# Units in pairs on four banks, heads on the partition halves, and group 0's decay numbers sent straight to their operands

**Profile.** How to read it: one execution, slowest core, us unless ns; L and a number is a source line. 1 busy time by engine, 2 the same in 40 slices (tenths; PEclk the granted TensorE clock), 3 DMA queues, 4 the chain that set the end, 5 groups by cost and what they waited for, 6 DMA issues and landing times.

```text
span 1117.7 us, 26106 instructions; the slowest of 8 cores (1107.7 to 1117.7 us)
## 1 busy us (share of the span) xinstructions
PE 876.7 (78%) x10458; PEld 444.8 (40%) x10458; DVE 822.8 (74%) x1281; ACT 743.7 (67%) x1286; POOL 575.1 (51%) x487
## 2 busy tenths in 40 slices
PE   2516676776675589989988998898799889987976
PEld 2302221222211245445544555454355545444643
DVE  2363999999996568766876787787678668765765
ACT  1027787788752658856875886787568768854455
POOL 0001777778887037726742872675167438703123
PEclk9997888889987689999999999999899999997999
DMA  8003544555551553025103402510250043015111
GB/s 267 0 1 48 61 59 65 70 75 76 69 73 18 179 105 65 3 62 107 30 6 96 95 5 54 113 33 3 67 112 18 29 95 75 3 52 105 27 24 30
DMA packets 115553, 69.13 MB, mean 62 GB/s; under 512 B 91161, under 2 KB 96065, under 8 KB 114408
## 3 DMA queue, kind: packets, MB, share of 16 engines
q1 hardware_dynamic: 110920, 64.10, 29.7%
q0 software_dynamic: 4512, 3.36, 1.3%
HBM read 22.62 MB, written 4.44 MB: 24 GB/s over the span
## 4 chain that ended last, share of the span: by engine, by line
PE 34%; DVE 17%; POOL 15%; ACT 14%; issue 13%; DMA 5%; SPq 1%; POOLq 0%; ACTq 0%; DVEq 0%
POOL Z L1594 11%; PE bank L870 8%; PE bank L904 5%; PE bank L956 3%; PE bank L884 3%; PE bank L986 2%; PE bank L974 2%; DMA decays_kept<-extra 2%; DMA SS<-decays_kept 1%; DVE O L2104 1%; ACT bank L1383 1%; PE bank L828 1%; PE bank L997 1%; DVE XP L1940 1%; ACT bank L1490 1%
## 5 line engine op out<-in xcount | busy, mean ns | idle before, releaser
L1874 DVE TENSOR_TENSOR_SCAN Z<-SS,bank 128x512 f32<-128x512 f32 x128 | 154.2, 1206 | 0.0
L1594 POOL TENSOR_TENSOR Z<-Z,folded_weights 128x512 f32<-128x512 f32 x96 | 127.3, 1332 | 48.9 <-DVE Z L1874 48.9
L870 PE MATMUL bank<-folded_weights,work 128*64 128x128 f32 x1856 | 135.2, 293 | 5.6 <-ACT bank L1383 3.3
L1320 ACT ACTIVATE SS<-extra,small 128x504 f32<-128x504 f32 x128 | 90.3, 714 | 52.3 <-DVE Z L1874 49.2
L870 PEld LDWEIGHTS bank<-folded_weights,work 128*64 128x64 f32 x1856 | 108.5, 145 | 36.5 <-issue 32.4
L1648 POOL TENSOR_TENSOR SQ<-SQ,folded_weights 128x512 f32<-128x512 f32 x68 | 85.8, 1271 | 69.8 <-DVE SQ L2215 68.8
L2031 DVE SCALAR_TENSOR_TENSOR work<-SQ,bank 64x512 f32<-64x512 f32 x116 | 79.5, 685 | 46.7 <-ACT SQ L1415 45.2
L1654 POOL TENSOR_TENSOR SQ<-O,SQ 128x512 f32<-128x512 f32 x74 | 97.0, 1314 | 23.6 <-ACT O L1499 22.4
L333 POOL DMA_DIRECT2D decays_kept<-extra x45 | 30.1, 674 | 133.7 <-ACT extra L1373 119.7
L956 PE MATMUL bank<-SQ,work 128*32 128x64 f32 x3200 | 94.0, 223 | 0.3
L756 PE MATMUL bank<-SS,channel_groups 128*128 128x512 f32 x128 | 77.8, 696 | 20.6 <-DVE Z L1874 18.5
(11 more groups left out here) (323 smaller groups left out, 2040.5 us busy)
## 6 DMA issues: line engine op xcount, KB each, us to landing
work<-XP SPq DMA_DIRECT2D x116, 134.0 KB, 2.5
extra<-SQ SPq DMA_DIRECT2D x32, 256.0 KB, 4.8
extra<-work SPq DMA_DIRECT2D x32, 256.0 KB, 5.2
Y<-Y SPq DMA_DIRECT2D x28, 256.0 KB, 4.1
block_weights<-callw SPq DMA_DIRECT2D x8, 735.0 KB, 4.4
decays_kept<-extra POOLq DMA_DIRECT2D x39, 64.0 KB, 3.0
work<-decays_kept SPq DMA_DIRECT2D x88, 24.0 KB
SS<-dec_rhs SPq DMA_DIRECT2D x2, 1024.0 KB, 6.9
```

The lines of the kernel that those rows point to most:

```text
L870: last = mm(bank[3][64 * b:64 * b + 64, 128 * j:128 * j + 128], XS[(k // 2) % 2][b][:, PADL * q + at:PADL * q + at + L], w, start=False, s ...
L1320: A(dA[te % 3][:, :, 1:L], dt_wide[te // 2 % 4].rearrange("p (s l) -> p s l", l=L)[:, :, 1:L], ACT.Exp, scale=negA[:, te % S1:te % S1 + 1] ...
L1594: g.tensor_tensor(hc[t_ % 11], hs[t_ % 4], c_rep[k % 2][t_ % 2], ALU.mult).then_inc(sg("s1_hc"), 1)
L1874: v.tensor_tensor_scan(hs[t_ % 4], decay1[t_ % 3], weighed(t_), 0.0, ALU.mult, ALU.add).then_inc(sg("s1_h"), 1)
```

**Timings so far.**

- time of three runs: 1120.41, 1120.99, 1122.82 us; median 1120.99
- span of the profiled execution, slowest core: 1117.7 us (all cores 1107.7 to 1117.7)
- TensorE matmul busy: 876.7 us, 78%
- TensorE weight load busy: 444.8 us, 40%
- VectorE busy: 822.8 us, 74%
- ScalarE busy: 743.7 us, 67%
- GpSimd busy: 575.1 us, 51%
- mean granted TensorE clock, die 0 and die 1: 0.932, 0.929

**Task.**

```python
x = x + L0(gn(x)); x = x + L1(gn(x))         # two other stages, not touched by the change
x = x + L2(gn(x)); x = x + L3(gn(x))         # two rounds each, along columns and then along rows: 8 block calls

def mamba2(x, Win, Wconv, bconv, dt_bias, A_log, D, gn_w, Wout):     # sequences of 64 tokens, 64 channels
    z, xBC, dt = split(x @ Win)               # 128, 160 and 8 columns
    xBC = silu(causal_conv(xBC, Wconv, bconv))
    xh, Bm, Cm = split(xBC)                   # 8 heads of 16, two states of 16
    dt = softplus(dt + dt_bias); A = -exp(A_log)
    y = ssd(xh, dt, A, Bm, Cm) + reversed(ssd of the reversed sequence) + D * xh
    return rmsnorm(y * silu(z), gn_w) @ Wout

def ssd(xh, dt, A, Bm, Cm):
    cum = cumsum(dt * A)
    scores = (Cm @ Bm.T) * exp(cum[l] - cum[s]) * dt[s]      # 64 x 64 for each head and sequence, l >= s
    return scores @ xh
```

**Modification.** A unit's tile now has the two heads of a pair on the partition halves, and both sequences with four head pairs along the columns. Decays use four PSUM banks (0, 1, 2, 7) and units go in pairs. The z, square-sum and output matmuls work on one sequence each, on a partition half or on half of the rows. The scores are needed on both halves: for group 0 VectorE writes four pieces, for the others a transfer copies them (`spread_scores`). Group 0's decay numbers go from SBUF to the operands without DRAM, part by part. The z tanh goes to SBUF, the order of the head is changed, and constant matmuls are added ahead of the projections and around the scores of group 0. Constants and weights are laid out to match.

```diff
-        MM = [SQ[:, 2048 + 512 * i:2560 + 512 * i] for i in range(3)]
-        DK = [SQ[:, 3584:4096], O[:, 2048:2560], O[:, 2560:3072]]
+        MM = [SQ[:, 2048 + 512 * i:2560 + 512 * i] for i in range(3)] + [SQ[:, 1536:2048]]
+        DK = [SQ[:, 3584:4096], O[:, 2048:2560], O[:, 2560:3072], sb("decays3", BANK)]
+        DECAYS = [bank[i] for i in (0, 1, 2, 7)]
...
+        def first_rows(eng, c, k, name, part):
+            at = 32 * k + 6 + 8 * part
+            eng.dma_start(LHS[k][0][at:at + 8, :], SPLIT[name][part][0:32, :]).then_inc(sg(FIRST_OF[k]), 16)
+        def first_cols(eng, c, k, name, part, done, heads=range(2)):
+            for hh in heads:
+                at = 32 * k + 3 * hh + part
+                place, cols = RHS[k][0][at:at + 1, :], SPLIT[name][part][hh:32:2, :]
...
+                eng.dma_start(place, cols).then_inc(sg(done), 16)
...
                 rows_of_x(0)
-                keep_decays(sp, "M", c)
-                sp.wait_ge(sg("decay_frames"), 128)
-                sp.wait_ge(sg("stored_M"), (c + 1) * 48)
-                decay_rows(sp, 0, 0, "M")
...
+                for part, step in enumerate(STEPS):
+                    sp.wait_ge(sg(f"{step}_M"), c + 1)
+                    first_rows(sp, c, 0, "M", part)
+                    if c != OWN_CALL:
+                        first_cols(sp, c, 0, "M", part, "first_distance", (0,))
...
+                if groups > 1:
+                    keep_decays(sp, "M", c)
...
+                def spread_scores(g):
...
+                    for b in range(NB):
+                        for hh in range(2):
+                            sp.dma_start(GM[g % 2][64 * hh:64 * hh + 64, BANK * b:BANK * b + BANK],
+                                         GM_OF_B[64 * b:64 * b + 64, :]).then_inc(sg(f"gm_spread{g % 2}"), 16)
...
                 for i in range(min(4, 2 * groups) if c != OWN_CALL else 0):
                     z(i)
                 if c == OWN_CALL:
                     keep_clock(22, 0)
+                else:
+                    keep_clock(8, 6)
...
-                                last = mm(bank[3][64 * b:64 * b + 64, 128 * j:128 * j + 128],
-                                          XS[(k // 2) % 2][b][:, PADL * q + at:PADL * q + at + L], w, start=False,
-                                          stop=(at == 1), tile_position=(0, 64 * b), skip_group_check=True)
+                                for hh in range(2):
+                                    h, to = slice(64 * hh, 64 * hh + 64), 128 * j + 64 * b
+                                    last = mm(bank[3][h, to:to + 64],
+                                              XS[(k // 2) % 2][b][:, PADL * q + at:PADL * q + at + L], w[:, h],
+                                              start=False, stop=(at == 1), tile_position=(0, 64 * hh),
+                                              skip_group_check=True)
...
-                    return mm(bank[u % 3], LHS[k][r][:, 2 * a:2 * a + 128], cols, start=(k == 0), stop=(k == 1),
-                              skip_group_check=True)
+                    for hh in range(2):
+                        last = mm(DECAYS[u % 4][64 * hh:64 * hh + 64, :], pair_rows(LHS[k][r], u % 8, hh), cols, start=(k == 0),
+                                  stop=(k == 1), tile_position=(0, 64 * hh), skip_group_check=True)
+                    return last
...
-                    for hd in range(2):
-                        last = mm(bank[out_bank(g, groups)], wog[hd], Z2[:, TOK * hd + BANK * g:TOK * hd + BANK * g + BANK],
-                                  start=(hd == 0), stop=(hd == 1))
+                    for b in range(NB):
+                        last = of_sequence(bank[out_bank(g, groups)], b, wog, Z2[:, TOK * b + BANK * g:TOK * b + BANK * g + BANK])
...
-                keep_clock(12 if c == OWN_CALL else 4, 2)
+                    keep_clock(3, 0)
                 scores(0)
+                if c != OWN_CALL:
+                    keep_clock(4, 0)
...
-                for tau in range(FIRST, units + 2):
-                    if 0 <= tau + 3 < units:
-                        distance(tau + 3)
-                    if 0 <= tau + 2 < units:
-                        decay_logs(tau + 2)
-                    if 0 <= tau - 1 < units:
-                        y(tau - 1)
+                for tau in range(-4, units + 4, 2):
+                    for u in (tau + 4, tau + 5):
+                        if u < units:
+                            distance(u)
+                    if tau == -2:
+                        for i in range(6, 2 * groups):
+                            z(i)
+                    for u in (tau + 2, tau + 3):
+                        if 0 <= u < units:
+                            decay_logs(u)
+                    for u in (tau - 2, tau - 1):
+                        if 0 <= u < units:
+                            y(u)
...
+                    if g == 0:
+                        for b in range(NB):
+                            for hh in range(2):
+                                of, to = slice(64 * b, 64 * b + 64), slice(64 * hh, 64 * hh + 64)
+                                last = v.tensor_tensor(grid(GM[0][to, BANK * b:BANK * b + BANK]), grid(bank[6][of, :]),
+                                                       C("diag2")[of].unsqueeze(1).broadcast_to([64, 8, L]), ALU.mult)
```

More of the change, by code:

```diff
@@ L263, in folded @@
             wbc = [FW[:, 256 + 128 * t:384 + 128 * t] for t in range(2)]
-            wog = [FW[:, 512 + 128 * h:640 + 128 * h] for h in range(2)]
+            wog = FW[:, 512:576]
             return wx, wbc, wog, FW[:, 768:1280], small[:, 56 + c % 2:57 + c % 2]
@@ L352, in own_cols @@
[L352 to L358, removed]
-                    sg(done or f"{PARTS_OF[k]}{g % 2}"), 16)
+            rows = kept[NAMES.index(name), g].rearrange("j (r x) n -> (j r) (x n)", x=4)
@@ new lines, in first_parts, with parts_until @@
+        def first_parts(eng, c, k):
+            own = c >= OWN_CALL
+            eng.wait_ge(sg(FIRST_OF[k]), 48 * ((2 * (c + 1) + own, c + 1)[k]))
+            if k == 1 or c != OWN_CALL:
+                eng.wait_ge(sg(FIRST_BY_POOL[k]), 48 * ((c + 1 - own, 2 * (c + 1))[k]))
+        def parts_until(k, c, g):
+            count = 0
+            for c_ in range(c + 1):
+                for g_ in range(2 - g % 2, shape_of(c_)[0] if c_ < c else g + 1, 2):
+                    count += 3
+            return 16 * count
@@ L606, in call @@
                     rows_of_x(g)
+                    if c != OWN_CALL:
+                        spread_scores(g - 1)
                     rows_of_decay(g)
+                if groups > 1 and c != OWN_CALL:
+                    spread_scores(groups - 1)
                 if c + 2 < 8:
@@ L910, in distance @@
                     if u == 0:
-                        for name, count in z_copies(c, 2 * groups):
+                        for name, count in z_copies(c, min(4, 2 * groups)):
                             pe.wait_ge(sg(name), count)
[L913 to L920, removed]
+                        first_parts(pe, c, 0)
+                    elif u % 8 == 0:
+                        pe.wait_ge(sg(f"distance_parts{r}"), parts_until(0, c, u // 8))
+                    if u in (1, 2) and groups > 1:
+                        pe.wait_ge(sg("normed"), c * NCHUNK + u + 2)
+                    if u >= 4 and multiplied_by_dve(u - 4, units):
+                        pe.wait_ge(sg("multiplied"), by_now(multiplied_until, c, u - 4))
+                    if u >= 4 and not multiplied_by_dve(u - 4, units):
+                        pe.wait_ge(sg("exponent_kept"), by_now(exponents_until, c, u - 4))
                     decay_matmul(u, 0).then_inc(sg("distances"), 1)
@@ L1015, in call @@
                 project_x(0, 1)
-                for i in range(4, 2 * groups if c != OWN_CALL else 0):
+                for i in range(4, min(6, 2 * groups) if c != OWN_CALL else 0):
                     z(i)
@@ L1033, in stream_x_and_bc @@
                             project_x(k, half)
-                    g = every(tau, 8, -3, groups)
-                    if g is not None and g > 0:
+                    g = bc_at(tau, 4, groups)
+                    if g is not None:
                         scores(g)
@@ L1169, in call @@
                     if tau == units - 4 and groups > 1:
                         project_out(late)
-                    if tau == units - 3 and groups > 1:
-                        sum_squares(late)
-                    if tau >= units:
-                        sum_half(tau - units)
-                        out_half(tau - units)
-                    g = every(tau, 8, 15, groups)
-                    if g is not None and g < groups - 2:
-                        sum_squares(g)
-                    g = every(tau, 8, 16, groups)
@@ L1180, in call @@
-                    if g is not None and g < groups - 2:
-                        project_out(g)
-                    stream_x_and_bc(tau)
```

(28 more changed lines are left out.)

491 lines of the change are left out of this document (284 added, 207 removed).

**Predicted.** TensorE was taken as the bound mid-call, a chain of waits at the head. Savings of 2.5 + 3.8 + 1.6 = 7.9 us in six full calls, about 47 us, 43 kept, gave 1078 us, range 1048 to 1106.

**Outcome.** The edit cost 5.6% of the run time.

The changed kernel takes 1181.03 us, median of four runs (1180.33 to 1190.48), where the kernel before takes 1120.7 us (1116.62 to 1122.82). The ratio is 1.0557, 95% interval 1.051 to 1.0605: 5.6% slower. The profiled execution spans 1179.2 us on the slowest core. In some executions of any of these kernels the cores of one die show a lower granted clock and the time is some per cent longer; the ratios in this document leave those out.

The account below looks back on a forecast made before the run.

Parts of the forecast that it names:

- Waits between engines in the new order eat some of it.: Whole kernel: of about 47 us summed saving, new waits between engines take some, so 43 us is kept.
- TensorE is the bound, so 3.8 us less matmul time is 3.8 us less a call: Full calls: output projections and late sum of squares on partition halves run side by side, saving 3.8 us of TensorE each call.
- Four decay banks and units in pairs should lose fewer waits: Block calls: four decay banks and units in pairs lose fewer waits; no size given.
- Neutral: the decay matmuls and the x projection: Split decay matmuls should overlap; x projection's twice as many 64-column matmuls take 1.15 us per 32, against about 1.0 now.
- The head: Call's head: direct transfers cut about 4.5 us before the first distance, four score products return 2.1; 2.5 us a call kept.
- The tail: Call's end: the four successive pieces, the first 1.13 us, are halved and give back about 1.6 us.
- The strongest way to the slower side: Split matmuls do not overlap; 64 decay matmuls add 14 us a call, about 1125 us; slower overall had chance 0.10.

**Why the prediction was wrong.**

The change was forecast to bring 1078 us and took 1181.03 us, 5.6% more than the kernel before. The main cause is that the new layout and the order of work around it add waits: TensorE, idle for 2.6 us between the first and the last y (the multiplication by x) of a full call before, is idle for 12.8 us after, and the first y comes 4.1 us later. 45 us of the loss are this, 7.5 us in each of six full calls; the other 19.5 us are call 6. Most of the 7.5 us comes with the layout and not with the pairs: with pairs and the fourth decay bank taken back, and the layout, the head order and the early B and C work kept, a full call still took 107.6 us (at least 105 with two added table loads taken off), for 108.1 with them and 100.6 in the kernel before.

**"Waits between engines in the new order eat some of it."** This step failed, and it is the largest. The sum came to 47 us of saving and 43 were kept, so all new waits were priced at 4 us. TensorE's idle time between the first and the last y rose by 10.2 us a full call, 61 us in six, which is more than the whole saving that was forecast.

**Call 6, a step that the prediction did not have.** The sum was made over six full calls alone. The change also moved the B and C work of call 6 five slots earlier (group 1: three; a slot is one step of the loop over units), through a helper that both loops share. Call 6 went from 84.2 to 103.7 us. Every kernel with only those slots put back in call 6, whatever else it changed in the full calls, had it at 84.4 to 88.1 us (six kernels), and one that left them early had it at 103.3. This is shown and it is a third of the loss.

**"TensorE is the bound, so 3.8 us less matmul time is 3.8 us less a call".** This step failed. The size of the saving was nearly right for the output projections: one takes 1.08 us for 1.91. The late sum of squares saved nothing: its halved matmuls ran at the lower clock level, behind y's wait, and took the same 1.98 us as before in the call that was read. TensorE's busy time between the first and the last y fell by 5.1 us, but that fall goes with the pairs: with the same layout unit by unit (three kernels) it was busy for 59.6 to 64.5 us a full call there, for 60.7 in the kernel before. The bound was read from the kernel before and held to be that of the kernel after. With the waits that the change adds, TensorE's time alone no longer sets the length. The Trainium skill says in "TensorEngine Tiling (Array Packing)", section "PSUM Bottleneck", that tiling speeds up TensorE but not the evacuation of PSUM, which may become the bottleneck after a fourfold speedup. The traces agree in part: distances and logarithms wait for VectorE and ScalarE, though no engine but TensorE is above 74% in that stretch (VectorE 47.84 and ScalarE 49.81 of 67.7 us).

**"Four decay banks and units in pairs should lose fewer waits".** This failed too, though the diff showed the reason. There are eight banks and all were in use, so a fourth decay bank took the one of the square sums and outputs, and these went onto y's two. y then waited for the scaling of the output, 7.7 us a full call. In the kernel before, moving those sums and outputs onto y's banks, with the later slots that go with it, brought 1195.26 us, 12.7 us more a full call. In the changed kernel, moving them to the bank of the scores won 2.0 us a full call, about 12 us: new waits ahead of the sums and outputs themselves (29.5 us in the run) and longer ones ahead of distances and logarithms (45.2 us for 26.7) took the rest. The bank of the scores is a shared one too, so what the sharing costs by itself lies open. Pairs are not the fault: taken away, with the shared banks kept, a full call went from 108.1 to 118.3 us; taken away with the fourth bank, it stayed at 107.6. The Trainium skill asks in "Perfetto Trace Analysis", section "Matmul Optimizations", that all eight PSUM banks be used; here all eight were in use before and after, and what counted was which work shared one.

**"Neutral: the decay matmuls and the x projection".** For TensorE this was right. The x projection's 64 matmuls of 64 columns take 2.08 us for 2 x 1.02 us of 16 wider ones each, and the decay halves overlap (19.0 us of TensorE in a full call for all of them, for 20.6 before). What the prediction did not price is the operand on the other side: with two heads on the partition halves, the scores are needed on both, and three groups of a full call get them by transfers. With the layout kept and nearly all else in the old order, VectorE waited 87.8 us for those copies and a full call took 111.9 us for 100.6. With the scores made earlier in that order, VectorE waited 1.0 us and the call took 107.6 us. So the wait for the copies is part of what the layout costs, 4.3 us or up to 6.9 (that kernel loads two more tables a call, 1.28 us each), and not all of it. The changed kernel also makes the scores early. Moving them back by four slots for groups 2 and 3, and two for group 1, cost 11.7 us a full call.

**The head.** It was forecast that the direct transfers save 4.5 us on the way to the first distance and the four products of the scores give 2.1 us back, 2.5 us a call in the sum. The first distance came 2.3 us earlier (20.0 us after a call's start for 22.3), half of the forecast. The four products took 2.79 us for 0.69, as forecast. In the call that was read, the first product of exponential and scores came at 24.4 us for 23.9, and the mean first y at 33.7 for 29.6: no gain, and 4.1 us lost. Ahead of that y stand now the whole x projection of the next quarter, the B and C work of group 1 and two more pairs, and the x projection waits 2.5 us a call for the bias that ScalarE writes once x is gated, behind the four products. With the x gate ahead of the four products that wait went and the first y came 2.8 us earlier, but the B and C projection then waited longer for a transfer (24.7 us in the run, for 5.0), and the kernel gained nothing (1162.05 us for 1157.94).

**The tail.** The four pieces at a call's end fell from 3.73 to 1.94 us, as forecast, but the tail from the last y on only from 7.8 to 7.3 us: one third of the 1.6 us. ScalarE's logarithms and exponentials and VectorE's scaling lie in between.

**The strongest way to the slower side** was named as matmuls that do not overlap. They overlap; the slower side came from the waits. Its time was also summed wrongly: 14 us more in each of six calls are 84 us, which leads from 1078 to about 1162 us and not to 1125.

Of the 7.5 us a full call, 2.0 go when the sums and outputs leave y's banks. How the rest divides among the layout with its copies, the head order, the constant matmuls added there, and the early B and C work is open. It is open too how much is the clock's own part: a full call has 16.3 us at the lower level for 5.8, and call 6 had 40.8 for 13.7, of which 17 to 24 were left with its old slots. Half of the 10.5 us added in a full call, 5.3 us, is an upper estimate for it, as TensorE runs at half its clock there. In the call that was read, each of the three stretches at the lower level began during an idle stretch of TensorE or just after one.

**What to carry to other kernels.**

A bound read from the profile holds for the order of work it was read in: if a change adds a dependency, first look for what waits on it, and only then count the bound engine's saving. When all eight banks are in use, a deeper rotation for one kind of work is paid by another: ask who loses the bank, and whether its reader is in time. When a layout moves a result to other partitions, ask which other operand must follow it, and when. And follow a shared helper into every loop that calls it: a third of this loss lay in a call that the change had no reason to touch.

**What the runs showed of the hardware.**

Two float32 matmuls of 64 output rows on the two halves of the output partitions run side by side almost without loss: four of 512 columns take 1.08 us, where four of the full width take 1.98 us by the same timeline. Narrow ones do so too: 64 with 64 columns each take 2.08 us at the clock's upper level, where two times 16 with 128 columns take 2 x 1.02 us.

At the lower level, four such matmuls of 512 columns took 1.98 us for 1.08: the halved work took as long as the full work at the upper level.

A wait's length says little about what removing it brings. The shared banks made y wait 7.7 us a full call in the changed kernel, and leaving them won 2.0; in the kernel before, the same sharing, with the later slots, brought 59.9 us of waits and cost 76 us. The copies of the scores made VectorE wait 14.6 us a full call, and making the scores earlier won 4.3.
